# Drawing an expert's two split first products at one place of the schedule, with their weight parts one filler earlier

## The edit

With AHEAD at 3 the weight parts of a product stand four (w_hi) and three (w_lo) products in front of it. filler() is changed so that, where the last product of a call is a split "hid", its "gate" is taken in the same call, and the next call takes one less (owed).

```diff
 SPLIT_FROM = 3
-AHEAD = 2
+AHEAD = 3
...
+    owed = 0
+
     def filler(n):
-        taken = []
-        while n:
+        nonlocal owed
+        taken, owed, n = [], max(owed - n, 0), max(n - owed, 0)
+        while n > 0:
             taken.append(fill.pop(0))
             n -= taken[-1][0] not in ("w_hi", "w_lo")
+            if n == 0 and taken[-1][0] == "hid" and taken[-1][1] >= SPLIT_FROM:
+                owed, n = 1, 1
         return taken
```

## The program it belongs to

```python
# mixture of layer 0: the products of W1 and W3 are the "first products"
h = jnp.einsum('nc,ech->neh', xf, W1)           # "hid"
g = jnp.einsum('nc,ech->neh', xf, W3)           # "gate"
y = jnp.einsum('neh,ehc->nec', jax.nn.silu(h) * g, W2)   # "out"
out = jnp.einsum('nec,ne->nc', y, comb)
# recurrence of layer 0, one token after the other
S = S * dt[:, :, None, :] + sa[..., None] * bt[:, :, None, :] + vt[..., None] * kt[:, :, None, :]
y = jnp.einsum('bhij,bhj->bhi', S, rt)
...
xn = _layernorm(x)
x = x + _L0_attn_ref(xn, ...) + _L0_ffn_ref(xn, ...)
xn = _layernorm(x)
x = x + _L1_attn_ref(xn, ...) + _L1_ffn_ref(xn, ...)
```

## The kernel as it stood

| what | value |
|---|---|
| median of 3 runs | 311.1 us (310.88 to 313.29) |
| time of the profiled execution | 312.04 us |
| span in the profile, slowest core (of 8: 307.1 to 310.3) | 310.3 us |
| TensorE matmul busy | 278.5 us, 90% |
| TensorE weight load busy | 226.9 us, 73% |
| VectorE busy | 181.3 us, 58% |
| ScalarE busy | 135.1 us, 44% |
| GpSimd busy | 122.9 us, 40% |
| granted TensorE clock, by core | 0.966 to 0.984 |

### One profiled run, no edit

One profiled execution on the slowest core, in us unless ns is written; L12 is line 12 of the kernel. 1 busy time (PEld: TensorE's weight loads), 2 busy tenths in 40 slices (PEclk: granted clock), 3 DMA queues, 4 the chain that ended last, 5 costly groups with the idle time before them and its releaser, 6 DMA issues. The chain is left out here.

```text
span 310.3 us, 7544 instructions; the slowest of 8 cores (307.1 to 310.3 us)
## 1 busy us (share of the span) xinstructions
PE 278.5 (90%) x2848; PEld 226.9 (73%) x2848; DVE 181.3 (58%) x441; ACT 135.1 (44%) x329; POOL 122.9 (40%) x193
## 2 busy tenths in 40 slices
PE   6899899999988589869999998889979979999995
PEld 5433574558867477758888986768868879899994
DVE  4463666677657977244342167844965575567563
ACT  2434827358682113765223204374557333434330
POOL 7239747743747335337600000552222242423320
PEclk9999989999999999999998799999999999999999
DMA  6930000000000000000000004960000000000000
GB/s 132 315 133 0 3 1 0 3 0 3 2 0 2 0 4 3 2 2 2 2 2 2 0 2 108 299 204 2 2 1 3 0 2 0 19 2 2 1 2 17
DMA packets 3074, 9.95 MB, mean 32 GB/s; under 512 B 224, under 2 KB 1760, under 8 KB 2784
## 3 DMA queue, kind: packets, MB, share of 16 engines
q1 hardware_dynamic: 3040, 9.48, 10.6%
HBM read 9.22 MB, written 0.26 MB: 31 GB/s over the span
## 5 line engine op out<-in xcount | busy, mean ns | idle before, releaser
L1544 PE MATMUL bank<-experts,hid 128*128 128x128 f32 (+1 forms) x416 | 51.2, 287 | 4.7 <-issue 2.6
L1544 PEld LDWEIGHTS bank<-experts,hid 128*128 128x128 f32 (+1 forms) x416 | 46.8, 196 | 7.8 <-issue 6.2
L1544 PE MATMUL bank<-x_parts,F_parts 128*128 128x256 f32 (+1 forms) x270 | 51.9, 325 | 0.7 <-POOL F_parts L830 0.7
L1544 PEld LDWEIGHTS bank<-x_parts,F_parts 128*128 128x128 f32 x270 | 36.8, 189 | 6.6 <-issue 3.8
L890 POOL CAST F_parts<-mix_chain 128x512 fp32r<-128x512 f32 x12 | 7.3, 611 | 77.6 <-DMA mix_chain<-in_F 40.8
L1122 ACT ACTIVATE act<-bank 128x512 f32<-128x512 f32 x36 | 21.6, 614 | 29.4 <-PE bank L1544 29.0
L1544 PE MATMUL bank<-ra,bk 64*128 64x128 f32 (+1 forms) x292 | 21.3, 280 | 8.5 <-ACT A_layer L944 3.5
L1544 PEld LDWEIGHTS bank<-ra,bk 64*128 64x128 f32 x292 | 18.3, 186 | 10.2 <-issue 8.0
L1494 DVE SCALAR_TENSOR_TENSOR hid<-act,bank 128x512 f32<-128x512 f32 x36 | 24.4, 680 | 1.9 <-ACT act L1122 1.7
L1115 ACT ACTIVATE bk<-bank,neg_max 128x128 f32<-128x128 f32 x64 | 17.4, 383 | 15.9 <-DVE neg_max L1476 15.9
L930 ACT ACTIVATE mix_chain<-bank 128x128 f32<-128x128 f32 (+1 forms) x25 | 8.1, 341 | 28.9 <-PE bank L1544 28.9
(11 more groups left out here) (236 smaller groups left out, 580.0 us busy)
## 6 DMA issues: line engine op xcount, KB each, us to landing
experts<-in_W SPq DMA_DIRECT2D x3, 768.0 KB, 13.6
experts<-in_F SPq DMA_DIRECT2D x1, 2304.0 KB, 11.6
mix_chain<-in_F SPq DMA_DIRECT2D x1, 1024.0 KB, 8.9
pack_proj<-in_pack_proj SPq DMA_DIRECT2D x1, 804.0 KB, 9.9
xd_inv<-in_F SPq DMA_DIRECT2D x1, 768.0 KB, 7.5
x_tile<-in_x SPq DMA_DIRECT2D x2, 256.0 KB, 4.1
mix_chain<-in_F SPq DMA_DIRECT2D x1, 512.0 KB, 4.8
pack_mix<-in_pack_mix SPq DMA_DIRECT2D x1, 485.0 KB, 7.6
```

The costliest lines, as they stand in the source:

```text
L1544: return pe.matmul(dst, lhsT, rhs, start=start, stop=stop, skip_group_check=onto)
```

## Expected

TensorE was taken as almost gapless to about 87 us, then bound by a VectorE, ScalarE and GpSimd chain to 138 us. Terms -0.67 + 0.45 + 0.3 - 0.3, about -0.2 us, gave 310.9 us from 311.1, range 309.0 to 312.9.

## Timing with the edit

Change in run time: -0.37%.

The changed kernel took 310.91 us (median of 17 runs, 309.92 to 312.23). The kernel before, run in the same rounds, took 311.93 us (17 runs, 310.88 to 313.29). The ratio is 0.9963, with a 95% interval of 0.9948 to 0.9978: about 1.1 us faster. A few runs of any of these kernels fall into a disturbed state of the chip, and the ratios here leave them out.

What follows compares the result with a forecast made beforehand.

Steps and rivals of the forecast that it cites:

- A filler is free in a wait: From about 87 to 138 us, a filler costs nothing if shorter than the TensorE wait it stands in.
- One more filler of lead for the weight parts removes the 0.67 us wait: At the product at 87.21 us, about 2 us more lead ends the wait for GpSimd: -0.67 us.
- The pairing costs 0.45 us in all: Pairing mostly trades waits: +0.45 us at level 8, +0.3 us in the inverse, -0.3 us at levels 0 and 16.
- At level 1 the second product is free: From 95.72 to 98.16 us, 2.44 us holds one 0.96 us product; two, 1.92 us, still fit.
- slow case: Paired remainders on GpSimd and a gate multiplication on VectorE delay four levels 0.9 us each: 314.7 us; slower by over 1%: 0.09.
- At level 2, the place left empty, the wait grows to 2.1 us: The product after the emptied place waits for VectorE about 2.1 us instead of 1.14 us: nothing won.
- Level 8 loses 0.45 us: Two products stand before a wait of only 0.51 us, so about 0.45 us is lost.
- The empty places at levels 0 and 16 give back 0.3 us: The chain may start its next product earlier there, at most 0.96 us each; counted as 0.3 us in all.
- The empty place behind level 64: It widens the 0.49 us wait in front of 137.97 us; no separate term in the sum.
- The inverse loses 0.3 us: The doubled place after level 64 costs some 0.3 us more, as the inverse has only small waits.
- Up to about 87 us TensorE is almost gapless: In the first part where the change acts, TensorE hardly waits; apart from the weight-part wait, no gain was counted.

## Looking back

### Why the prediction held in its number and not in its reasons

**The main cause of the outcome is TensorE's clock, which the prediction did not price.** The forecast was 310.9 us, 0.2 us less than before, reached by adding and subtracting waits. The kernel took 310.91 us, but against the kernel before in the same rounds it gained 1.1 us (ratio 0.9963, 0.9948 to 0.9978). That the two figures agree to 0.01 us is luck: the forecast started from 311.1 us, a median of three runs, and the kernel before took 311.93 us in the rounds that were compared. Stretch by stretch at a full clock, the changed kernel is only 0.1 us shorter (145.51 against 145.62 us over the part of the program that changed). The other 1.0 us goes with fewer spells in which TensorE is granted half of its clock: over all cores and runs the mean granted clock was 0.976 and 0.978 for the kernel before, in two sets of rounds, and 0.983 and 0.984 for the changed one. A line through the spans and clocks of all runs puts 1.9 us on each 0.01 of clock, so these figures make 1.0 to 1.5 us (an estimate), and at equal clock it leaves 0.1 to 0.4 us for the change. That the clock can do this without any order being changed was shown with the kernel before: when three groups of 16 of its products were issued twice, inside waits of 2.02, 1.31 and 1.22 us, it did more work in the same full-clock time (51.7 us for the levels), its mean clock rose to 0.986 and it ran in 0.9943 of the time. "A filler is free in a wait" was the prediction's rule; such work was worth more than free.

**One more filler of lead for the weight parts removes the 0.67 us wait: right; that it gains 0.67 us: half of it.** The wait went, but TensorE's next wait, for ScalarE's copies, grew from 0.33 to 1.03 us (with the lead alone, to 1.16 us): what came next was bound by ScalarE, not by the weight part. Only further down, in the last level's wait for ScalarE (1.22 to 0.89 us with the lead alone), did some of it come back. The term of the sum was -0.67 us; at a full clock the lead alone measured -0.34 us, and pairs with the lead against pairs without it -0.36 us.

**The pairing costs 0.45 us in all: 0.25 us measured, but not where it was put.** That is the full-clock time of the kernel with the pairs alone, against the kernel before. Its places follow.

**At level 1 the second product is free: right.** The wait for GpSimd's ra shrank from 1.48 to 0.78 us, and the next products began 2.44 us behind the start of the pair, as they had behind the single product. But TensorE got two new waits right behind them, 0.59 and 0.54 us. These are VectorE's rows after the change, core 4:

```profile
94.16 2.46 DVE L1225 COPY_PREDICATED A_layer<-level_mask,bank 128x512 f32<-128x512 int32 x2
96.42 0.70 DVE L1391 TENSOR_TENSOR hid<-act,bank 128x512 f32<-128x512 f32 x1
97.06 2.43 DVE L1225 COPY_PREDICATED A_layer<-level_mask,bank 128x512 f32<-128x512 int32 x2
```

Both are waits for a PSUM bank that a copy of level 1 empties. The first ended at 96.76 us, right behind the first two copies. The second ended at 98.48 us, behind the third copy, in front of which the gate's multiplication (0.70 us) now stands. The prediction had that multiplication in its slow case only; the other half of that case, weight remainders in front of the rescaling of ra on GpSimd, did not come here, as the two remainders ran behind it (95.46 to 96.33 us).

**At level 2, the place left empty, the wait grows to 2.1 us: it came to 1.35 us,** as the chain itself moved.

**Not foreseen: the 2.02 us wait at level 4 vanished.** It too was a wait for a PSUM bank. Banks are handed out in turn, so one filler more or less shifts every later bank. Before, the second pair of products of level 4 needed a bank last held by level 2's second pair, which VectorE empties late; after, both its banks had been held by level 2's first pair. The same shift is behind the two new waits above: before, those products needed the banks that the first and the second copy of level 1 empty; after, those of the second and the third.

**Level 8 loses 0.45 us: right in sign, too small.** The wait behind its pair grew from 0.51 to 1.19 us instead of being filled. From the start of the product or pair there to the end of that wait it was 3.64 us and is 5.01 us, 1.4 us more. Here the shift of the banks worked the other way: the products behind the wait now needed the last of level 8's four copies, and before the last but one.

**The empty places at levels 0 and 16 give back 0.3 us: right.** Each product of the chain behind them starts 0.13 us earlier after the one in front (1.84 instead of 1.97 us at level 0, and the same at level 16). The empty place behind level 64 was neutral, as forecast: the wait there grew from 0.49 to 1.46 us, by as much as the product that left had taken.

In all the levels became 1.2 us longer.

**The inverse loses 0.3 us: wrong in sign.** One filler fewer was woven into it, with the same products in all. Two waits for VectorE, 0.6 us together, were gone, and it became 0.5 us shorter.

**"Up to about 87 us TensorE is almost gapless", so nothing was counted there: wrong.** Before, TensorE waited 0.84 us for ScalarE between 42 and 48 us, on six of the eight cores (0.66 and 0.65 us on the other two). The gate product of the first pair, moved in front of it, filled that wait. These are the rows of core 0, before and after:

```profile
44.54 0.46 PE L1544 MATMUL bank<-pack_proj,mix_chain 128*128 128x128 f32 x2 [0.84 <-ACT mix_chain L983]
44.05 0.46 PE L1549 MATMUL bank<-pack_proj,mix_chain 128*128 128x128 f32 x2 [0.15 <-ACT mix_chain L988]
```

The stretch fell by the same 0.7 us, from 10.09 to 9.40 us.

So the terms were off by up to 1 us each way and cancelled: by place, -0.7 us ahead of the first level's stretch, -0.1 us up to the levels, +1.2 us in them, -0.5 us behind them. Trying halves of the change tells the same. With the lead and only the pairs ahead of the second half's levels the kernel ran in 0.9916 of the time (1.1 us of full-clock time; the other 1.5 us, by subtraction, go with the clock). With the lead and only the pairs in those levels it ran in 1.0022 of the time, an interval that holds 1, and was 1.0 us longer at a full clock than with the lead alone. So the late half of the change costs full-clock time, and leaving it off was better than the whole change: 1.14 against 0.1 us at a full clock, while the intervals of the two ratios just touch.

**What is not shown.** It is open what places a spell. Filling waits in an otherwise unchanged kernel took the spells near 106 us from 4 cores to none, so waits count. But the same run also had fewer near 165 us (1 core instead of 6), where nothing was filled. And with the levels in the very order that had spells near 106 us on 5 of 8 cores, pairing a few products 30 to 60 us earlier in the program took them away too. Where spells fall was counted in one execution of each kernel (two for the whole change); only the mean clocks rest on 7 to 26 runs.

### What to carry to other kernels

When a reordering moves time by a per cent or less, cut both traces at the same products, compare each stretch on cores whose granted clock is full there, and only then speak of waits; the rest is the clock, and its mean over all cores and runs is the number to compare. A wait that is taken away on an in-order engine helps only by as much as the next releaser leaves of it (here 0.34 of 0.67 us), so look one wait further down. Where buffers are handed out in turn, moving one item changes who waits for whom for every later item.

### What the runs showed of the hardware

Useless matmuls made a kernel faster: three groups of 16 products, issued again inside waits of 1.2 to 2.0 us, gave 0.9943 of the time. In these traces spells at half clock last 3.4 or 6.8 us almost always. One near 106 us costs a core 1.3 us (53.0 against 51.7 us for the levels) and one of 6.8 us near 165 us costs it 3.2 us (28.65 against 25.45 us). No wait of TensorE in the levels of the kernel before is longer than 2.04 us, and still its clock fell on 4 of 8 cores near 106 us, within that longest wait or up to 1.2 us behind its end. The Trainium skill, in "TensorE: Matmul & The Clock Gate" under "A second HAM failure mode: psum-queue depth-cycling", describes another kernel whose short, frequent idles between groups of matmuls make the clock go back and forth between half and full. The spells near 106 us agree with it: they come with waits of 1.48, 1.14 and 2.02 us in a row, and were gone when the last of these was partly filled.

A spell also fell where TensorE hardly waited: from 145 to 160 us it was busy for 13.92 of 15.00 us on core 4 of the kernel before, its longest wait there was 0.35 us, and its products were mostly 64x64; from 160 us on it was busy for 7.05 of 7.60 us, and at 167.6 us the clock halved. Busy time as the profile counts it did not protect it.
